# Keeping the LSTM's forget gate in PSUM between ScalarE and VectorE

**Profile.** How to read it: one execution, slowest core, us unless ns; L and a number is a source line. 1 busy time by engine, 2 the same in 40 slices (tenths; PEclk the granted TensorE clock), 3 DMA queues, 4 the chain that set the end, 5 groups by cost and what they waited for, 6 DMA issues and landing times.

```text
span 475.8 us, 8808 instructions
## 1 busy us (share of the span) xinstructions
PE 412.5 (87%) x2317; PEld 333.4 (70%) x2317; DVE 366.2 (77%) x868; ACT 327.3 (69%) x627; POOL 252.7 (53%) x250
## 2 busy tenths in 40 slices
PE   1779999998899999889999989996688988869975
PEld 1567777786678877789998889996665655423344
DVE  4989999944376867777776677678889999966766
ACT  1358888888877665766676776774367777769734
POOL 2448666656575645546654456557676768510000
PEclk9999999999999999999999999999699999989988
DMA  7700000000000000000000000000000000000008
GB/s 264 300 1 0 1 0 0 0 1 1 1 0 0 0 3 0 0 1 0 1 1 0 0 2 1 1 2 0 1 1 1 1 0 1 0 0 1 0 30 323
DMA packets 3626, 11.20 MB, mean 24 GB/s; under 512 B 785, under 2 KB 1169, under 8 KB 3217
## 3 DMA queue, kind: packets, MB, share of 16 engines
q1 hardware_dynamic: 3600, 10.90, 6.1%
HBM read 6.71 MB, written 4.19 MB: 23 GB/s over the span
## 4 chain that ended last, share of the span: by engine, by line
DVE 32%; PE 24%; issue 20%; ACT 9%; POOL 9%; DVEq 2%; DMA 1%; POOLq 1%; ACTq 0%; SPq 0%
PE ps L892 6%; PE ps L894 6%; PE ps L893 6%; DVE c L774 5%; DVE gates L749 4%; POOL gates L436 3%; DVE gates L770 3%; DVE st L607 3%; PE ps L886 3%; ACT gates L486 3%; ACT gates L501 2%; DVE c L633 2%; DVE half L613 2%; DVE X L814 2%; POOL h_lo L404 2%
## 5 line engine op out<-in xcount | busy, mean ns | idle before, releaser
L486 ACT ACTIVATE gates<-ps,lstm_bias 128x256 f32<-128x256 f32 (+2 forms) x312 | 159.9, 560 | 22.6 <-PE ps L894 17.2
L892 PE MATMUL ps<-h_hi,w_hi 128*128 (+3 forms) x264 | 87.5, 331 | 10.4 <-ACT gates L486 10.4
L892 PE MATMUL ps<-rec_hi,w_hi 128*128 (+3 forms) x240 | 80.7, 336 | 7.7 <-DVE rec_lo L705 7.6
L893 PE MATMUL ps<-h_lo,w_hi 128*128 (+3 forms) x264 | 84.0, 318 | 0.0
L894 PE MATMUL ps<-h_hi,w_lo 128*128 (+3 forms) x264 | 83.9, 318 | 0.0
L749 DVE TENSOR_TENSOR gates<-gates 128x336 f32<-128x336 f32 (+2 forms) x72 | 45.5, 632 | 48.1 <-ACT gates L501 48.1
L894 PE MATMUL ps<-rec_hi,w_lo 128*128 (+3 forms) x240 | 79.2, 330 | 0.0
L893 PE MATMUL ps<-rec_lo,w_hi 128*128 (+3 forms) x240 | 79.1, 330 | 0.0
L501 ACT ACTIVATE gates<-c 128x336 f32 (+5 forms) x72 | 35.1, 487 | 59.2 <-DVE c L774 52.5
L429 POOL TENSOR_TENSOR rec_lo<-gates,rec_hi 128x256 f32 (+5 forms) x48 | 49.6, 1034 | 41.1 <-DVE rec_hi L753 41.1
L892 PEld LDWEIGHTS ps<-h_hi,w_hi 128*128 128x128 f32 x264 | 50.5, 191 | 18.8 <-issue 10.7
(11 more groups left out here) (97 smaller groups left out, 782.9 us busy)
## 6 DMA issues: line engine op xcount, KB each, us to landing
out<-X SPq DMA_DIRECT2D x6, 512.0 KB, 2.7
X<-x SPq DMA_DIRECT2D x2, 1024.0 KB, 13.5
c<-lstm_w SPq DMA_DIRECT2D x1, 1792.0 KB, 10.4
X<-x SPq DMA_DIRECT2D x3, 512.0 KB, 7.8
out<-X SPq DMA_DIRECT2D x4, 256.0 KB, 2.1
X<-x SPq DMA_DIRECT2D x2, 256.0 KB, 4.2
graph_sb<-graph SPq DMA_DIRECT2D x1, 256.0 KB, 2.9
lin_sb<-lin_w SPq DMA_DIRECT2D x2, 128.0 KB, 12.6
```

The lines of the kernel that those rows point to most:

```text
L486: nc.scalar.activation(dst, ps[:, k_bank, 0:n], func, bias=bias).then_inc(done, 1)
L892: nc.tensor.matmul(out_at, w_hi[:, m, w], hi, start=start, stop=False)
L893: nc.tensor.matmul(out_at, w_hi[:, m, w], lo, start=False, stop=False)
```

**Old kernel.**

- median of 3 runs: 479.18 us
- the profiled execution: 477.62 us, span 475.8 us, granted clock 0.972
- busy: TensorE / VectorE / ScalarE / GpSimd: 412.5 / 366.2 / 327.3 / 252.7 us
- chain that ended last, by engine: VectorE 32%, TensorE 24%, issue 20%, ScalarE 9%, GpSimd 9%

**Reference program.**

```python
h = relu(layernorm(x))
h = relu(adj @ (h @ Wg0 + bg0)); h = relu(adj @ (h @ Wg1 + bg1))
for p in 1, 2, 3, 4:                       # windows of p nodes, nw = 128 // p
    for s in range(p):                     # one LSTM step, state (hid, c)
        i, f, g, o = split(x_s @ Wih[p-1].T + hid @ Whh[p-1].T + bias[p-1])
        c = sigmoid(f) * c + sigmoid(i) * tanh(g)
        hid = sigmoid(o) * tanh(c)
    h[:, last node of each window] = hid
x = x + h
h = relu(layernorm(x))
out = h aggregated over A_hat; relu(batchnorm(out @ W1.T + b1)) @ W2.T + b2; batchnorm
x = x + out
```

**Modification.** ScalarE writes the sigmoid of the forget gate back into the PSUM bank that it read it from, instead of into SBUF. VectorE's product f * c reads that bank and writes it, and the sum reads it as one operand. ScalarE's wait before the forget gate moves to TensorE, which now waits for the cell of the job before in these banks ahead of the forget gate's matmuls. In the first layer, tanh of the cell goes to PSUM bank 7 except for the last tile. Two single waits guard bank 7 at the start and the end of that use.

```diff
+        def forget_bank(job):
+            bank = 4 * job.q + F_
+            return ps[:, bank:bank + 1, 0:GB * windows(STAGES[job.k][0])]
+        def tanh1(t):
+            return gates[:, 0, F_, :] if isinstance(t, int) and t == NT - 1 else ps[:, 7, :]
...
-                    at_least(act, {I_: c_ready, G_: hid_ready, F_: c_ready, O_: hid_lo_ready}[gt], buffers_used)
+                    if gt != F_:
+                        at_least(act, {I_: c_ready, G_: hid_ready, O_: hid_lo_ready}[gt], buffers_used)
                     act.wait_ge(gate_done, job.gates + m + 1)
-                    gate(4 * q + gt, gates[:, q, gt, 0:n], func_of(gt),
+                    gate(4 * q + gt, forget_bank(job)[:, 0, :] if gt == F_ else gates[:, q, gt, 0:n], func_of(gt),
...
+                    if isinstance(i, int) and i == 5:
+                        act.wait_ge(ahatT_ready, 1)
-                    nc.scalar.activation(tanh1, cell1, ACT.Tanh).then_inc(tanh_ready, 1)
+                    nc.scalar.activation(tanh1(t), cell1, ACT.Tanh).then_inc(tanh_ready, 1)
...
-                    nc.vector.tensor_tensor(hid1, gates[:, 1, O_, :], tanh1, ALU.mult).then_inc(hid_ready, 1)
+                    nc.vector.tensor_tensor(hid1, gates[:, 1, O_, :], tanh1(t), ALU.mult).then_inc(hid_ready, 1)
...
-                    nc.vector.tensor_tensor(gates[:, q, F_:F_ + 1, 0:n], gates[:, q, F_:F_ + 1, 0:n], c_at,
-                                            ALU.mult).then_inc(fc_ready, 1)
+                    nc.vector.tensor_tensor(forget_bank(job), forget_bank(job), c_at, ALU.mult).then_inc(fc_ready, 1)
...
-                    nc.vector.tensor_tensor(c_at, gates[:, q, F_:F_ + 1, 0:n], gates[:, q, I_:I_ + 1, 0:n],
+                    nc.vector.tensor_tensor(c_at, forget_bank(job), gates[:, q, I_:I_ + 1, 0:n],
                                             ALU.add).then_inc(c_ready, 1)
...
-            def lstm_products(job):
+            def lstm_products(job, buffers_used):
                 for gt in gate_order(s):
+                    if gt == F_:
+                        pe.wait_ge(c_ready, buffers_used)
...
+                if isinstance(job.number, int) and job.number == NT + 1:
+                    pe.wait_ge(hid_ready, NT - 1)
-                lstm_products(job)
+                lstm_products(job, job.number - 1)
...
-                lstm_products(job)
+                lstm_products(job, last_buffers(job))
```

More of the change, by code:

```diff
@@ L151, in gnn_kernel @@
         gates = sb("gates", [P, 2, 4, TC])
-        cell1, tanh1, hid1 = gates[:, 1, F_, :], gates[:, 0, F_, :], c[:, 3, :]
+        cell1, hid1 = gates[:, 1, F_, :], c[:, 3, :]
         f_in = sb("f_in", [P, TB, P])
```

**Outcome.** The kernel now needs 3.9% less time.

The changed kernel takes 458.91 us (median of 4 runs, 458.14 to 460.17) against 478.39 us before; the ratio is 0.9606, with a 95% interval of 0.9586 to 0.9627. The profiled execution has a span of 458.4 us at a granted clock of 0.972, as before.

A forecast was written before the change was run, and what follows sets the result against it. TensorE was taken as near its limit from 140 to 320 us, VectorE as nearly full after 340. Some 13 us off the chain, less perhaps 4 for TensorE's limit, left about 9: 469.5 us predicted, range 461.5 to 476.5.

The forecast's parts named there:

- the stretch, its size and the price without it: VectorE's cell sum, stretched by GpSimd's work: 48 sums take about 24 us with a PSUM operand instead of 53.8.
- nothing in the first layer: First layer: no gain, because its product isn't among the stretched instructions.
- nothing for the new wait: TensorE's wait for the cell before refilling the forget bank: counted as nothing, behind 12 matmuls or 1.8 us.
- the term for the gain: Sum's 24 us on the chain: some 13 us go, TensorE's limit keeps perhaps 4, about 9 left.
- half in the LSTM's slots, half in the closing stage: The gain of about 9 us split evenly between the LSTM's slots and the closing stage.
- 30/54: Part of the sum's 24 us on the whole span's chain that goes, some 13 us.
- TensorE's limit: Windowed LSTM, 140 to 320 us: TensorE, busy 20.00 of 20 us in one stretch, keeps back perhaps 4 us.
- VectorE is nearly full there: After 340 us, aggregation beside the last LSTM stage: VectorE itself is nearly full.

**Why the prediction was right in its mechanism and too small by half.**

The forecast was 469.5 us, in a range of 461.5 to 476.5; measured were 458.91. Two stages matter here: the slots, which are the LSTM steps of p = 2 to 4 (about 120 to 327 us of the kernel before), and the closing loop, in which the last LSTM step runs beside the second layer's aggregation (327 to 424 us). The sum of the cell adds f * c, VectorE's product, and i * g, GpSimd's.

**Main cause.** VectorE's sum of the cell had two SBUF inputs, and GpSimd's work stretched it. With one input in PSUM its 48 instances take 23.9 us instead of 53.8. With only the sum put back to two SBUF inputs, and all else as changed, the kernel took 473.94 us instead of 458.91; with only the product put back it took 460.98. With all operands in SBUF, but GpSimd's i * g and most of its low parts (the hidden state less its rounded high part) cut to 16 columns, the sums of 336 and 256 columns took 0.509 and 0.425 us instead of about 1.04 and 1.05. The Trainium skill, page "SBUF — State Buffer", section "Who interferes with whom", states that a VectorE instruction with two SBUF inputs contends with a GpSimd instruction that reads SBUF, and that one with at most one SBUF input doesn't, outside certain modes. By that rule the sum is freed, and these traces agree: 2.24 us beside a gather with two SBUF inputs, 0.42 us beside one with an input in PSUM.

**Right: the stretch, its size and the price without it.** The prediction put the 48 sums at about 24 us after the change, read from an instruction with a PSUM operand that took 0.67 us inside a longer GpSimd operation. They took 23.9.

**Right: nothing in the first layer, and nothing for the new wait.** The first slot starts at 119.0 us instead of 119.6; it starts at 120.6 with the sum put back, at 117.9 with the product put back, and at 120.3 with only the wait moved. With the wait alone moved to TensorE the kernel took 478.67 us against 478.26, ratio 1.0018 (0.9991 to 1.0046). After the change no wait of TensorE for the cell shows between 115 and 320 us.

**Wrong: the term for the gain, 13 us less 4, "half in the LSTM's slots, half in the closing stage".** The prediction took the sum's share of the whole span's chain, 5% or 24 us, let 30/54 of it go, and took off 4 us for TensorE's limit, which left 9. (9 us off 479.18 is 470.2 and not 469.5; the difference doesn't matter here.) The profiled spans differ by 17.4 us: 9.4 less in the slots, 8.4 less in the closing loop, 0.6 less before them and 1.0 more behind. The step that failed is the use of one chain share, 5% of the span for the sum, for two stages with different limits. The chain of the kernel before, asked for the slots (115 to 335 us) and for the closing loop (335 to 415 us); the sum is L774, the product L770:

```profile
by line: issue 12.2%; PE ps L892 11.0%; PE ps L894 10.9%; PE ps L893 10.7%; DVE c L774 9.7%; DVE gates L749 7.3%; POOL gates L436 7.0%; DVE gates L770 5.6%; ACT gates L501 5.2%; ACT gates L486 4.2%; DVE h_hi L756 2.7%; POOL h_lo L404 2.1%;
...
by line: issue 17.4%; DVE X L814 9.7%; DVE half L613 9.4%; DVE st L833 8.5%; DVE st L607 8.4%; DVE gates L770 4.3%; ACT f_in L481 3.3%; DVE c L774 3.1%; DVE half L615 2.9%; PE ps L961 2.9%; PE ps L894 2.8%; PE ps L892 2.8%; PE ps L893 2.8%;
```

The sum is 9.7% of 220 us, 21.3 us, in the slots, and 3.1% of 80 us, 2.5 us, in the closing loop. So the chain's 24 us lay almost wholly in the slots, and the slots should not have been halved: 21.3 x 30/54 is 11.8 us, and 9.4 came. The 2.4 us kept back fit a limit by TensorE, since the gates' matmuls are 71% of the chain between 115 and 325 us after the change; no run shows that it was this and not the stall that moved on (last paragraph of this part).

**Wrong: the closing loop priced by the sum's share of the chain.** There VectorE is the limit. From the first gather to the end of the loop's last statistics it was busy 88.72 of 97.60 us before and 79.92 of 89.20 after, so its idle time hardly changed (8.9 and 9.3 us) and what it was spared shortened the loop nearly one for one. The prediction said itself that VectorE is nearly full there, but didn't price the stage by it. Between 326 and 400 us the seven sums took 10.9 us, and after the change the same seven took 3.0: 7.9 us less, where the chain's share gave 2.5 us in all. With the sum alone freed the loop took 88.9 us instead of 96.9, which is just that excess.

The prediction also left out the product, which was stretched in the closing loop too: seven took 7.3 us, two of them 2.32 and 2.35 us beside gathers of 2.1 us, and after the change seven took 2.9. That omission cost it little. With the product alone freed the loop took 95.4 us, 1.5 less, because the sums then stood beside the gathers and seven took 13.8 us. With both freed it took 88.5, only 0.4 less than with the sum alone. Of the 12 us that sums and products were spared, 8.8 show in VectorE's busy time in the loop. Most of the rest moved on: a cast of the hidden state took 2.10 us beside a gather (the longest before took 0.70), and a small scalar operation 2.00 us (0.17 before).

**Also not priced: GpSimd.** VectorE's two-input instructions cost GpSimd time too. Its low parts took 1034 ns on average before, 929 after, and 927 with only the product freed; its i * g took 1028 before, 961 after, and 965 with only the sum freed. With only the product freed the slots took 204.4 us instead of 207.7, though that product had hardly been stretched there. Some stall moved on as well: VectorE's hidden-state product, which kept two SBUF inputs, rose from 45.5 to 51.9 us over 72 instances.

**What to carry to other kernels.**

Compare an instruction's mean with the same instruction in a quiet moment, or with one of the same width that has an operand in PSUM. An excess that ends when GpSimd's operation ends is contention, and here one PSUM input removed it from the two-input instructions. Price it stage by stage: where a chain sets the pace, take the share of the chain in that stage; where the engine itself is full, take its whole excess of busy time, and ask which instruction will stand beside the long operation next. A mean over a group hides the few instances that stand behind a long operation of the other engine; look at the longest.

**What the runs showed of the hardware that was not expected.**

- The stall isn't a slower rate. Beside a gather of 2.1 us the two-input instruction of 256 columns ends about 0.3 us after the gather (330.29 + 2.14 = 332.43, the product ends at 332.72), and alone it takes 0.42 us. In the kernel before, the sum of 256 columns ends 0.27 to 0.29 us after the GpSimd operation that it began beside, that of 336 columns 0.36 to 0.38 and that of 512 columns 0.54 to 0.56. That is in each case about 0.14 us less than it takes unstretched (0.42, 0.51 and 0.69 us). It fits an instruction that is held until the other has ended.
- What begins first isn't held. Before the change the product of 336 columns that began 0.27 us ahead of a low part of 256 columns took its 0.50 us, and the low part 0.82; with the product reading PSUM the same low part took 0.74.
- One SBUF input isn't always safe. After the change a cast of the hidden state from SBUF to SBUF, begun 0.24 us into a gather of 2.19 us, took 2.10 us and ended 0.15 us after it; the longest cast of this line before the change took 0.70. Whether it ran in one of the modes that the rule under the main cause excepts, no run shows:

```profile
323.25 2.19 POOL L457 TENSOR_TENSOR pre<-h_hi,h_lo 128x512 f32<-128x512 f32 x1
323.49 2.10 DVE L768 CAST h_hi<-gates 128x256 fp32r<-128x256 f32 x1
```

- Where the output goes doesn't matter: a product with two SBUF inputs and a PSUM output still took up to 2.328 us, while one with a PSUM input and an SBUF output took 0.41 us inside a gather of 2.16 us.
- An input in PSUM costs VectorE hardly anything here: 508 ns for the sum of 336 columns with one, 502 ns for the unstretched i * g of the same width that VectorE forms in first steps with two in SBUF. The Trainium skill, page "VectorE: DVE Perf Modes", section "The TRN2 errata", gives 120 cycles of fixed cost from PSUM against 58 from SBUF, an estimate of 65 ns more at its 0.96 GHz; these two-input instructions don't show it, and the measurement decides.
